# A fixed second tile for each expert: changing where a mixture-of-experts kernel gets its tiles from

## What was changed

The batches go in groups of 4, 4, 4, 2, 2, and the first 8 tiles hold the first two groups (8 batches). Tile 8 + e is the next 128 rows of expert e, at a fixed place of the table and with the weights that are already loaded. Only what an expert has beyond two tiles goes through a worked-out table, and for that there are 2 extra tiles (more in a branch, as before), whose `w1` is loaded again. So there are 18 tiles as before: 16 fixed and 2 extra. The token number stands in the rows as a whole number, unused rows carry a number beyond the last token, and the fixed tiles' output scatter reads it straight from the rows, without `name_rows`. The filler products are gone. Besides, the third context load goes ahead of two loads of x, the mask is turned into numbers in pieces of its own (`note_masks`), and the steps of the groups are put in another order among the Gram products.

```diff
-    SIZES = (4, 4, 2, 4, 2)
+    SIZES = (4, 4, 4, 2, 2)
-    EARLY = 3
+    EARLY = 2
+    FIXED = 2 * E
+    EXTRA = 2
-    SLOTS, OUTS = 8, 8
+    SLOTS, OUTS = FIXED, 8
-        TILES, TILES_MAX = E + LATE, E + LATE_MAX
+        TILES, TILES_MAX = FIXED + EXTRA, FIXED + EXTRA_MAX
...
@@ sync
+            load_ctx(3)
             load_x(2)
             load_x(3)
-            load_ctx(3)
...
             def load_tile(t, first):
                 if t >= SLOTS:
-                    sp.wait_ge(out_ready, t - SLOTS + 1)
+                    before_it = t - SLOTS
+                    sp.wait_ge(out_written[before_it % OUTS], 16 * (before_it // OUTS + 1))
                 sp.dma_start(slots[:, t % SLOTS, :], first).then_inc(slot_in[t % SLOTS], 16)
             sp.wait_ge(early_placed, 16 * FIRST[EARLY])
             for e in range(E):
                 load_tile(e, token_rows[e * CAP:e * CAP + P, :])
-            sp.wait_ge(first_row_ready, 1)
-            firsts = [first_row(n) for n in range(2)]
-            sp.wait_ge(late_placed, 16 * (B - FIRST[EARLY]))
-            for n in range(2):
-                load_late_rows(n, firsts[n])
-            for n in range(2, LATE):
-                load_late_rows(n, first_row(n))
+            sp.wait_ge(late_placed, 16 * (B - FIRST[EARLY]))
+            for e in range(E):
+                load_tile(E + e, token_rows[e * CAP + P:e * CAP + 2 * P, :])
+            def load_extra(n):
+                first = sp.value_load(first_row_i[0:1, n:n + 1], min_val=0, max_val=PLACES - P)
+                load_tile(FIXED + n, token_rows[bass.ds(first, P), :])
+            sp.wait_ge(first_row_ready, 1)
+            for n in range(EXTRA):
+                load_extra(n)
...
@@ gpsimd
             def scatter(t):
                 pool.wait_ge(out_ready, t + 1)
-                pool.indirect_dma_start(out=out_rows[:, :], out_offset=bass.IndirectOffsetOnAxis(ap=token[:, t:t + 1], axis=0),
+                of = slot_words[:, t, TOKEN:TOKEN + 1] if t < FIXED else token[:, t - FIXED:t - FIXED + 1]
+                pool.indirect_dma_start(out=out_rows[:, :], out_offset=bass.IndirectOffsetOnAxis(ap=of, axis=0),
...
             place_rows(0, 2)
             root_h(1)
+            place_rows(1)
             root_r(2)
-            place_rows(1, 0, 1)
             root_h(2)
-            place_rows(1, 1)
-            place_rows(2)
             root_r(3)
+            place_rows(2, 0, 2)
             root_h(3)
+            place_rows(2, 2)
             root_r(4)
-            place_rows(3, 0, 2)
             root_h(4)
-            place_rows(3, 2)
+            place_rows(3)
             place_rows(4)
...
@@ scalar
+            normalise(E)
+            keep_h2T(E)
+            normalise(E + 1)
+            for t in range(E, FIXED):
+                silu(t)
+                if t + 1 < FIXED:
+                    keep_h2T(t + 1)
+                if t + 2 < FIXED:
+                    normalise(t + 2)
             act_.wait_ge(table_ready, 1)
...
-            def late_tiles(start, stop):
+            def extra_tiles(start, stop):
                 for n in range(AHEAD):
-                    load_late_weights(start - E + n)
+                    load_extra_weights(start - FIXED + n)
                 normalise(start)
...
-            late_tiles(E, TILES)
+            extra_tiles(FIXED, TILES)
...
@@ vector
+            def note_masks(start, stop):
+                v.wait_ge(mask_seen_all, stop)
+                step.done(v.tensor_scalar(nan_or_0[:, start:stop], masked[:, start:stop], 0.0, NAN_BITS, ALU.is_gt, ALU.mult))
...
-            name_rows(4)
             product(4)
-            place(4)
-            count_late_tiles()
             finish(3)
-            name_rows(5)
             product(5)
-            find_late_rows()
             finish(4)
...
-            for t in range(7, TILES):
-                name_rows(t)
+            product(7)
+            count_extra_tiles()
+            finish(6)
+            product(8)
+            find_extra_rows()
+            finish(7)
+            product(9)
+            limit_extra_rows()
+            finish(8)
+            for t in range(10, TILES):
+                if t >= FIXED:
+                    name_rows(t)
                 product(t)
                 finish(t - 1)
...
@@ tensor
                 if part == 0:
-                    pe.wait_ge(w1_in[t % E], 16 * (t // E + 1))
+                    pe.wait_ge(w1_in[t % E], 16 * max(1, t // E))
...
             for t in range(5, E):
-                tile(t, E, early)
+                tile(t, E, fixed)
+            h2T_of(E)
+            down(E - 1, E - 1)
+            up(E, 0)
+            h2T_of(E + 1)
+            up(E, 1)
+            for t in range(E + 1, FIXED):
+                tile(t, FIXED, fixed)
             pe.wait_ge(table_ready, 1)
...
-            stay_busy(bank_m, 12)
-            h2T_of(E)
-            for t in range(E, TILES):
+            h2T_of(FIXED)
+            for t in range(FIXED, TILES):
                 tile(t, TILES, expert_of)
```

More of the change, by code:

```diff
@@ L22 @@
 NAN_BITS = 2143289344.0
-SKIP = 1000000.0
+SKIP = 1000000
 class Steps:
@@ L70, in build @@
     PLACES = E * CAP
-    LATE_MAX = (TOKENS - P + E * (P - 1)) // P
-    LATE = E + 2
+    FIXED = 2 * E
+    EXTRA_MAX = (TOKENS - P - 1) // P
+    EXTRA = 2
     PACK = 8
-    WORDS = (LATE_MAX + PACK - 1) // PACK
+    WORDS = (EXTRA_MAX + PACK - 1) // PACK
     PT = WORDS * PACK
-    SLOTS, OUTS = 8, 8
+    SLOTS, OUTS = FIXED, 8
     AHEAD = 2
@@ L79, in build @@
     MASKS = 4
-    assert E <= 8 and LATE < LATE_MAX and sum(SIZES) == B and max(SIZES) == GB
-    token_rows = nc.dram_tensor("token_rows", (PLACES + LATE_MAX * P, ROW), F32, kind="Internal").ap()
+    assert E <= 8 and EXTRA < EXTRA_MAX and sum(SIZES) == B and max(SIZES) == GB
+    token_rows = nc.dram_tensor("token_rows", (PLACES, ROW), F32, kind="Internal").ap()
     out_rows = out.rearrange("b s d -> (b s) d")
@@ L165, in build @@
         late_i, late_tiles_i = sb("late_i", [P, E], I32), sb("late_tiles_i", [P, E], I32)
-        late_fe, late_upto = sb("late_fe", [P, E, E]), sb("late_upto", [P, E])
+        extras, late_fe, late_upto = sb("extras", [P, E]), sb("late_fe", [P, E, E]), sb("late_upto", [P, E])
         jumps = sb("jumps", [P, 2, E])
@@ L172, in build @@
         experts_f, experts_i = sb("experts_f", [P, WORDS]), sb("experts_i", [P, WORDS + 1], I32)
-        first_row_i = sb("first_row_i", [P, PT], I32)
-        unfilled = sb("unfilled", [P, E + PT])
-        token = sb("token", [P, E + PT], I32)
+        first_row, first_row_i, last_row = sb("first_row", [P, PT]), sb("first_row_i", [P, PT], I32), sb("last_row", [P, 1])
+        unfilled = sb("unfilled", [P, PT])
+        token = sb("token", [P, PT], I32)
         slots = sb("slots", [P, SLOTS, ROW])
@@ L184, in build @@
         blank = slots[:, 0:BLANK, :].rearrange("p k n -> p (k n)")
+        row_token, slot_words = rows[:, :, TOKEN].bitcast(I32), slots[:, :, :].bitcast(I32)
         bank_g = [bank("bank_g0"), bank("bank_g1")]
@@ L333, in _ @@
                 load_tile(e, token_rows[e * CAP:e * CAP + P, :])
[L335 to L339, removed]
-            sp.wait_ge(first_row_ready, 1)
-            firsts = [first_row(n) for n in range(2)]
-            sp.wait_ge(late_placed, 16 * (B - FIRST[EARLY]))
-            for n in range(2):
-                load_late_rows(n, firsts[n])
-            for n in range(2, LATE):
-                load_late_rows(n, first_row(n))
+            sp.wait_ge(late_placed, 16 * (B - FIRST[EARLY]))
[4 more added lines that the diff above has]
+                load_tile(FIXED + n, token_rows[bass.ds(first, P), :])
+            sp.wait_ge(first_row_ready, 1)
+            for n in range(EXTRA):
+                load_extra(n)
             with more_tiles(sp):
-                for n in range(LATE, LATE_MAX):
-                    load_late_rows(n, first_row(n))
+                for n in range(EXTRA, EXTRA_MAX):
+                    load_extra(n)
         @block.gpsimd
@@ L616, in _ @@
             column_sums(4)
-            outer(2)
             see_mask(2)
-            keep_c(2)
-            exponents(1)
-            squares(2)
             keep_gram(5)
             column_sums(5)
-            exponents(2)
+            exponents(1)
+            outer(2)
+            see_mask(3)
+            keep_c(2)
             keep_gram(6)
             column_sums(6)
+            squares(2)
             outer(3)
-            see_mask(3)
             keep_c(3)
             normalise(0)
+            exponents(2)
+            keep_gram(7)
             keep_h2T(0)
-            squares(3)
-            keep_gram(7)
             column_sums(7)
             normalise(1)
+            squares(3)
             silu(0)
@@ L646, in _ @@
             keep_c(4)
+            squares(4)
             exponents(3)
-            squares(4)
             for t in range(2, E):
@@ L662, in word, with load_extra_weights @@
```

(149 more changed lines are left out.)

8 lines of the change are left out of this document (1 added, 7 removed).

## What the kernel has to compute

```python
def _L0_xattn_ref(q, k, v, mask, ...):            # q = layernorm(x), k = v = ctx_1024
    score = jnp.einsum('bhqd,bhkd->bhqk', Q, K) / dk
    attn = jnp.where(mask, -jnp.inf, score)       # no softmax
    ctx = jnp.einsum('bhqk,bhkd->bhqd', attn, V)
    ...
    x = residual + _linear(ctx, wo_w, wo_b)
    return ln_g * (x - mu) * jax.lax.rsqrt(var + LN_EPS) + ln_b

def _L0_ffn_ref(hidden_states, router_w, router_b, w1, w2):
    logits = x @ router_w + router_b
    route = jax.nn.softmax(logits, axis=1)
    max_prob, max_ind = jnp.max(route, axis=1, keepdims=True), jnp.argmax(route, axis=1)
    for e in range(num_experts):                  # 8 experts, 128 -> 2 * 512 -> 128
        a, g = jnp.split(x @ w1[e], 2, axis=1)
        y = jax.nn.silu(a) * g @ w2[e]
        out = jnp.where((max_ind == e)[:, None], y, out)
    return out * max_prob

x = x + _L0_xattn_ref(_layernorm(x), ...)
x = x + _L0_ffn_ref(_layernorm(x), ...)
```

## The kernel as it stood

| | before |
|---|---|
| device time, median of 3 (lowest, highest) | 150.92 us (150.21, 159.68) |
| the profiled execution's own time | 151.95 us |
| its span in the profile | 150.2 us |
| granted TensorE clock, mean share of full speed | 0.968 |
| busy: TensorE products / VectorE / ScalarE / GpSimd | 131.6 / 79.7 / 65.4 / 55.2 us |
| TensorE busy in 76 to 90 us, clock | 10.71 of 14.0 us, 0.88 |
| TensorE busy in 107.3 to 111.4 us, clock | 2.89 of 4.1 us (all but 0.3 of it filler and a transpose), 1.00 |
| TensorE busy in 111.4 to 141 us, clock | 29.21 of 29.6 us, 1.00 |

### One profiled run, no edit

How to read it: one execution, slowest core, us unless ns; L and a number is a source line. 1 busy time by engine, 2 the same in 40 slices (tenths; PEclk the granted TensorE clock), 3 DMA queues, 4 the chain that set the end, 5 groups by cost and what they waited for, 6 DMA issues and landing times. The chain is left out here.

```text
span 150.2 us, 3392 instructions
## 1 busy us (share of the span) xinstructions
PE 131.6 (88%) x1094; PEld 122.5 (82%) x1094; DVE 79.7 (53%) x369; ACT 65.4 (44%) x206; POOL 55.2 (37%) x83
## 2 busy tenths in 40 slices
PE   6989799999999997989939799998979999999800
PEld 2789699889999896979939699997649999999700
DVE  6445624819775666954440998799502443344300
ACT  3048264844777581435518635432215434532100
POOL 4044440000250485487103215847752224322420
PEclk9999999999999999999995999999999999999965
DMA  4999999997699999998633000111496767463010
GB/s 148 320 366 327 381 312 300 403 388 295 255 273 280 413 416 331 299 392 314 239 83 78 2 0 7 28 28 46 86 370 178 225 179 243 178 164 138 20 26 4
DMA packets 12701, 32.03 MB, mean 213 GB/s; under 512 B 1957, under 2 KB 5449, under 8 KB 12680
## 3 DMA queue, kind: packets, MB, share of 16 engines
q1 hardware_dynamic: 8856, 23.23, 45.8%
q10 hardware_dynamic: 2480, 6.87, 14.0%
q0 software_dynamic: 1344, 1.67, 3.7%
HBM read 28.47 MB, written 3.65 MB: 214 GB/s over the span
## 5 line engine op out<-in xcount | busy, mean ns | idle before, releaser
L1058 PE MATMUL bank_g<-ctx_sb 128*128 128x129 f32 x352 | 46.6, 278 | 1.4 <-DMA ctx_sb<-ctx_rows 1.4
L1058 PEld LDWEIGHTS bank_g<-ctx_sb 128*128 128x128 f32 x352 | 42.2, 191 | 2.2 <-DMA ctx_sb<-ctx_rows 2.2
L1193 PE MATMUL bank_g<-h2T,w_sb 128*128 128x128 f32 x288 | 39.3, 283 | 2.7 <-DVE actT L946 1.4
L1193 PEld LDWEIGHTS bank_g<-h2T,w_sb 128*128 128x128 f32 x288 | 35.8, 196 | 4.4 <-issue 2.0
L424 POOL DMA_INDIRECT out<-out_sb,token x18 | 17.5, 974 | 24.1 <-DVE out_sb L953 22.2
L946 DVE TENSOR_TENSOR actT<-gate_s,bank_g 128x512 f32<-128x512 f32 x18 | 12.3, 685 | 21.7 <-ACT gate_s L581 21.1
L581 ACT ACTIVATE gate_s<-bank_g 128x512 f32<-128x512 f32 x18 | 10.7, 594 | 27.2 <-PE bank_g L1193 27.2
L417 POOL DMA_INDIRECT token_rows<-rows,place_i x16 | 16.7, 1043 | 13.4 <-DVE place_i L882 10.0
L401 POOL TENSOR_SCALAR r_var<-sq_sum 100x4 f32<-100x4 f32 (+1 forms) x5 | 1.0, 207 | 31.4 <-ACT square L542 31.4
L568 ACT ACTIVATE h<-slots 128x128 f32<-128x128 f32 x18 | 8.8, 491 | 5.7 <-DMA slots<-token_rows 5.3
L1205 PE MATMUL bank_c<-w_sb,actT 128*128 (+1 forms) x72 | 9.6, 276 | 0.2 <-issue 0.2
(11 more groups left out here) (171 smaller groups left out, 204.2 us busy)
## 6 DMA issues: line engine op xcount, KB each, us to landing
ctx_sb<-ctx_rows SPq DMA_DIRECT2D x16, 709.5 KB, 16.0
w_sb<-w ACTq DMA_DIRECT2D x10, 512.0 KB, 4.4
w_sb<-w SPq DMA_DIRECT2D x8, 512.0 KB, 17.0
mask_sb<-mask SPq DMA_DIRECT2D x8, 282.0 KB
w_sb<-w SPq DMA_DIRECT2D x8, 256.0 KB, 16.4
token_rows<-slots ACTq DMA_DIRECT2D x1, 1584.0 KB, 19.4
slots<-token_rows SPq DMA_DIRECT2D x18, 66.0 KB, 2.2
x_sb<-x SPq DMA_DIRECT2D x4, 200.0 KB
```

The source lines that it names most:

```text
L1058: pe.matmul(to, rows_of[:, c, 0:D], rows_of[:, c, :], start=(c == 0), stop=False)
L1193: last = pe.matmul(bank_g[part][:, c * P:(c + 1) * P], w1_sb[:, t % E, at:at + P], h2T[:, t % 2, :], start=True, stop=True)
```

## Expected

TensorE was taken to bound the kernel, so only idle time and low clock could go. Terms of -3.0 + 1.2 - 0.7 - 0.4 summed to -2.9 us, forecasting 148.0 us, range 144.5 to 151.0.

## On the chip

Run time went up by 18.6%.

| | before | after |
|---|---|---|
| device time, median (lowest, highest) | 150.91 us (150.21, 159.68) | 180.64 us (177.6, 183.5), 4 runs |
| ratio to before | 1 | 1.1859, 95% interval 1.1785 to 1.1933 |
| the profiled execution's own time | 151.95 us | 182.2 us |
| its span in the profile | 150.2 us | 180.5 us |
| granted TensorE clock, mean | 0.968 | 0.955 |

The change makes the kernel some 28 us slower. The ratio is of undisturbed executions alone, so it is a little smaller than the quotient of the two medians; the profiled execution of after was a disturbed one, 3.9 us longer than the mean of the two undisturbed ones.

The account below looks back on a forecast made before the run.

Parts of the forecast that it names:

- The count of tiles: Where the change acts: 24 products of 128x128 for each of 18 tiles, before and after alike, about 2.9 us a tile.
- Tile 0 earlier by 2.1 us, and 0.9 us of low clock with it: First tile: rows lie ready after eight batches, so it starts near 77.4 us; 3.0 us gained in all.
- The reordered head, 0.4 us gained: Start of the kernel: its new order perhaps gives 0.4 us.
- The wait that leaves tile 8 and comes back ahead of tile 16, net nothing: Weight-load wait: resident weights remove it at tile 8, but extra tiles' loads return the 4.2 us ahead of tile 16.
- The low clock behind that wait, 1.2 us: After the moved wait ahead of tile 16: with filler products gone, the low clock costs an estimated 1.2 us.
- Late tiles without weight loads, 0.7 us: Late tiles: pacing without weight loads may give 0.7 us.
- the sum of -2.9 us: Whole kernel: -3.0 + 1.2 - 0.7 - 0.4 us, the net change forecast.
- The way out that the prediction named on the slow side: Behind the moved wait: low clock through all seven blocks adds 6.3 us against 3.0 gained, about 154.2 us; slower 0.09.

## Review

### Why the prediction was wrong

**The count of tiles.** The prediction took 24 products for each of 18 tiles, before and after alike. This step failed, and it is the whole outcome: after does 27 tiles, with 432 products by `w1` where before had 288. By the reference's choices, with 8 batches early in place of 10, expert 0 has 129 rows beyond its first tile, one more than its fixed second tile holds. So a third extra tile is needed where there is room for 2, and the kernel enters the branch behind the last tile, which then does nine tiles, eight of them empty. With the branch kept shut, and nothing else changed but that the 59 rows of the third extra tile were left out, the time fell from 180.64 to 151.18 us; with room for three extra tiles it was 155.22 us; with ten batches early and the old order of the groups, 150.35 us. The 32.0 us that the branch takes in the trace are nine tiles of 2.79 us and 6.9 us of a new start (3.7 us for the weight load, the rest mostly the low clock). The rows of before showed 18 tiles done, but not how many rows were left before an eleventh late tile was needed: by the count of choices there were exactly 10 late tiles, and room for 10. The number that decides a branch has to be worked out from the data for the new grouping; no duration in the profile holds it.

The other steps concern 18 tiles, and can be judged in the changed kernel with its branch kept shut, which was run twice, with one trace each time.

**Tile 0 earlier by 2.1 us, and 0.9 us of low clock with it,** because its rows would lie ready. TensorE no longer stood for the rows, but the gain was taken whole, as if nothing else bound. Tile 0 started at 81.09 and 80.08 us in the two traces, and at 79.79 us in the changed kernel itself; before it was 79.53: no gain. VectorE now does the third group's `take_x1(2)`, with 1.96 us of waiting for GpSimd, ahead of the fourth group's `take_m(3)`, and TensorE stands 1.79 us for that in both traces; another 0.73 us go by behind the transpose. The rows themselves were only just early in the first trace: the tile loads were asked for at 75.08 us, against 76.14 before, and ScalarE still waited 0.51 us for tile 0's rows, until 79.26 us. In the second they were asked for at 72.57 us and lay ready. The low clock at tile 0 was gone in one trace (1.13 us for its first eight products, where before took 1.91) and there in the other (2.05 us).

**The reordered head, 0.4 us gained.** The runs do not bear it out. VectorE's `part_b` comes later, and TensorE stops for 2.08 and 2.30 us near 21 us; in the first trace the granted clock was also 0.66 in the stretch from 20 to 30 us, in the second 1.00. With the head put back, the median fell by only 0.7 us, with overlapping intervals. In the trace ScalarE's copy `ctxT` then has TensorE wait 2.36 us at 64 us, and `ctxT` comes behind the last pieces of the mask, for whose transfers ScalarE waits until 65.3 to 66.0 us under either head. What the head costs is not settled beyond that.

**The wait that leaves tile 8 and comes back ahead of tile 16, net nothing.** The mechanism was right: the loads are issued behind the last fixed tile's SiLU and TensorE waits there. The size was too large: 0.94 and 1.48 us idle in the first trace, 0.94 and 1.66 in the second, 2.4 to 2.6 us and not 4.2. The load took 3.41 and 3.58 us and not 4.43, and tile 16 began 4.50 and 4.67 us behind the SiLU's start and not 6.08. So 1.4 to 1.8 us were won here.

**The low clock behind that wait, 1.2 us.** It came in the second trace (two groups of eight products at 1.88 and 1.91 us, where 1.06 is usual: about 1.7 us lost), in the changed kernel itself (1.92 and 1.64 us) and with room for three extra tiles (1.92 and 1.71 us), and not in the first trace (1.13 and 1.06 us). So the term was about right where the low clock came, and nothing in the rows of before tells when it comes. The Trainium skill, "TensorE: Matmul & The Clock Gate", in "What's actually happening", says that the low clock is the default state and that activity lifts it; the traces agree as far as they go: behind the 3.27 us wait of the branch the granted clock was 0.52 from 145.3 to 150.8 us, nearly all of it the lower of the two levels, 1.2 of 2.4 GHz, and 1.00 once TensorE had been at work again.

**Late tiles without weight loads, 0.7 us.** About right: 2.79 us a tile from 114.45 to 117.24 us, against 2.91 before, gives 0.12 us over eight tiles, 1.0 us.

For 18 tiles the sum of -2.9 us would have ended near nothing: with the branch kept shut the kernel took 151.18 and 151.33 us, the second time 1.0073 (1.0022 to 1.0125) of before. The last line of TensorE in the trace of before is

```profile
141.16 1.15 PE L1205 MATMUL bank_c<-w_sb,actT 128*128 x8 [0.22 <-issue]
```

so its last product ends at 142.31 us. In the first of the two traces tile 0 starts 1.56 us later than there and the last product ends 1.24 us earlier (141.07 us); in the second they are 0.55 and 0.84 us later (143.15 us). The profiled execution of before was itself 1.0 us above its median. That the new stops and the low clock took what the moved wait and the pace gave is read from these traces, and not shown by a run. The way out that the prediction named on the slow side, low clock through all seven last blocks for 154.2 us, occurred in no trace (its 154.2 us also left out the 1.1 us that its own sum had for the pace and the head).

### What to carry to other kernels

Where a kernel has room for a fixed number of tiles and a branch for the rest, count on the data how near the limit it stands before moving what decides the number; one row too many cost nine tiles and a restart here. Let such a branch do what is needed, not the worst case: with two tiles in it, not nine, the kernel took 162.07 us. Asking for its first loads before the tile that precedes it may save part of the restart; that was not tried. A gain from an earlier load is worth no more than the next wait allows: follow the engine from the old stop to the next thing that it needs. And read the clock in more than one trace of a kernel before a term of a sum rests on it.

### What the runs showed of the hardware

The low clock does not follow each stop of a like length, even in one kernel. In the first trace of the kernel with its branch kept shut, the stop of 2.08 us at 21 us was followed by a granted clock of 0.66 from 20 to 30 us, the stop of 1.79 us at 76 us by 1.00 from 79 to 82 us, and the stops of 0.94 and 1.48 us ahead of tile 16 by 1.00 from 134 to 139 us. In the second trace of that kernel the head's stop of 2.30 us left the clock of 20 to 30 us at 1.00, the same stop of 1.79 us, now at 74 us, was followed by 0.50 from 79 to 82 us, and the stops of 0.94 and 1.66 us by 0.66 from 134 to 139 us. What decides it stays open. Part of the spread of one kernel's times, such as 149.21 to 152.33 us, may come from this; that was not tried.

Entering the branch cost TensorE itself next to nothing: in the changed kernel its first transpose in there starts at 141.75 us, 0.15 us behind the last product outside. The Trainium skill, "Runtime: NRT & Kernel Launch", in "Instruction fetch mechanics", says that a taken branch whose target has not been prefetched stalls for the fetch; no such stall shows here, but the body follows directly in the program, so its entry need not be such a branch. The 3.7 us to the first product by new weights are, but for the transpose and these 0.15 us, the wait for the weights.
